# Dense matmuls without a reader between the small products of an experts stage

## What was changed

In `moe_tensor`, which runs three times: one dense matmul in the middle of each of the eight pooling groups (two per `pool(k)`), written to bank 4; three instead of two behind pooling; two ahead of each of the four groups of eight first-layer products; two ahead of the wait for Gelu's output; four instead of five ahead of the spreading back. That is 18 more in a stage, 54 in the kernel.

```diff
                     for t in range(4):
+                        if t == 2:
+                            keep_busy(pe, 4, 1)
                         at = (2 * k + q) * 2 * CH + t * 128
...
             mm.then_inc(sem("f_po"), 1)
 
-            keep_busy(pe, 7, 2)
+            keep_busy(pe, 7, 3)
             pe.wait_ge(sem("f_pm"), 2 * (f + 1))
...
             for n in range(B):
+                keep_busy(pe, 7, 2)
                 for r in range(B):
                     q = slice(r * C, (r + 1) * C)
...
+            keep_busy(pe, 7, 2)
             pe.wait_ge(sem("f_hT"), f + 1)
...
             mm.then_inc(sem("f_ot"), 1)
-            keep_busy(pe, 7, 5)
+            keep_busy(pe, 7, 4)
             pe.wait_ge(sem("f_bdl"), f + 1)
```

## The computation

```python
logits = jnp.einsum('bsd,ed->bse', x, gate_w) + gate_b
probs = jax.nn.softmax(logits, axis=1)
vals, idx = jax.lax.top_k(probs.transpose(0, 2, 1), K)
...
pooled = jnp.einsum('bked,bke->bed', gathered, topv)
ones = jnp.ones((E, Bn, 1), dtype=x.dtype)
h = jnp.concatenate([pooled.transpose(1, 0, 2), ones], axis=-1)
h = jax.nn.gelu(jnp.einsum('ebd,edh->ebh', h, weight1), approximate=False)
h = jnp.concatenate([h, ones], axis=-1)
out = jnp.einsum('ebh,eho->ebo', h, weight2)
...
outputs = outputs.at[jnp.arange(Bn)[:, None], flat_idx].add(weighted)
```

## Where the time went without the edit

| what | before |
|---|---|
| time, median of 3 runs | 614.7 us (612.15 to 614.9) |
| time of the profiled execution | 620.95 us |
| span of the profiled execution | 619.1 us |
| mean granted TensorE clock | 0.933 |
| TensorE matmul busy | 550.3 us (89%), 5429 matmuls |
| TensorE on the chain that ended last | 49% |
| dense matmuls of `keep_busy` (L572) | 118, busy 39.7 us |

### One profiled run, no edit

The page is one execution under the profiler, slowest core; times in us unless marked ns, Lnnn a source line. Parts: engine busy times, 40 slices in busy tenths (PEclk is TensorE's granted clock), DMA queues, the critical chain, the costliest instruction groups (busy, mean ns, idle before and its releaser), DMA issues.

```text
span 619.1 us, 12937 instructions
## 1 busy us (share of the span) xinstructions
PE 550.3 (89%) x5429; PEld 306.7 (50%) x5429; DVE 348.2 (56%) x624; ACT 310.3 (50%) x450; POOL 269.9 (44%) x226
## 2 busy tenths in 40 slices
PE   8789999999889889699988969995699977899986
PEld 3357667676644743533463646453132354555452
DVE  2667667677528734303856494569878560002873
ACT  6565666666548728137853682473143800004760
POOL 2048877777305089144320740610567751112420
PEclk9799999999979869699978989996799989999997
DMA  8500000000000003850000000069900288880003
GB/s 333 250 2 3 3 1 2 3 2 3 3 0 1 1 18 88 201 128 1 1 18 1 0 1 2 0 118 203 205 21 1 58 205 204 195 187 14 0 1 137
DMA packets 16329, 40.42 MB, mean 65 GB/s; under 512 B 2320, under 2 KB 7568, under 8 KB 15888
## 3 DMA queue, kind: packets, MB, share of 16 engines
q1 hardware_dynamic: 16272, 39.60, 25.0%
HBM read 9.53 MB, written 2.10 MB: 19 GB/s over the span
## 4 chain that ended last, share of the span: by engine, by line
PE 49%; DVE 17%; ACT 10%; POOL 9%; SPq 6%; issue 6%; DMA 2%; DVEq 0%; ACTq 0%; POOLq 0%
PE psum L187 7%; SPq L1574 6%; POOL arena L539 6%; PE psum L195 5%; PE psum L572 4%; POOL arena L547 3%; PE psum L869 3%; ACT rs L221 3%; PE psum L1262 3%; PE psum L1246 2%; PE psum L1609 2%; PE psum L331 2%; ACT sq L215 2%; DVE x_sb L816 1%; PE psum L977 1%
## 5 line engine op out<-in xcount | busy, mean ns | idle before, releaser
L539 POOL TENSOR_TENSOR arena<-arena,small 128x1024 f32<-128x1024 f32 x32 | 60.9, 1903 | 58.1 <-DVE small L505 58.1
L237 DVE TENSOR_TENSOR xn<-psum,rs 128x512 f32<-128x512 f32 x56 | 38.7, 691 | 71.5 <-ACT rs L223 71.0
L187 PE MATMUL psum<-x_sb,ep 128*128 128x512 f32 x128 | 67.8, 621 | 0.8 <-DMA x_sb<-in_x 0.8
L195 PE MATMUL psum<-sq,ep 128*128 128x512 f32 x128 | 66.2, 600 | 1.0 <-ACT sq L215 1.0
L1609 PE MATMUL psum<-arena,w_sb 128*32 128x512 f16 (+2 forms) x752 | 53.9, 386 | 10.6 <-DMA arena<-dft_sb 9.0
L215 ACT ACTIVATE sq<-psum 128x512 f32<-128x512 f32 x64 | 37.7, 588 | 49.3 <-PE psum L187 49.3
L500 DVE TENSOR_TENSOR arena<-psum,bias_nm 128x1024 f32<-128x1024 f32 x32 | 39.2, 1225 | 29.2 <-PE psum L331 29.2
L726 POOL TENSOR_TENSOR arena<-xn,arena 128x512 f16<-128x512 f32 x24 | 27.8, 1160 | 49.6 <-DVE arena L751 49.6
L442 ACT ACTIVATE arena<-arena 128x1024 f32<-128x1024 f32 x32 | 33.8, 1057 | 28.6 <-POOL arena L539 28.4
L221 ACT ACTIVATE rs<-psum,ep 128x512 f32<-128x512 f32 x64 | 43.7, 683 | 8.0 <-PE psum L195 7.8
L1609 PEld LDWEIGHTS psum<-arena,w_sb 128*32 128x32 f16 x752 | 29.5, 97 | 29.6 <-issue 10.5
(11 more groups left out here) (271 smaller groups left out, 1115.3 us busy)
## 6 DMA issues: line engine op xcount, KB each, us to landing
arena<-xn SPq DMA_DIRECT2D x16, 512.0 KB, 9.0
arena<-dft_sb SPq DMA_DIRECT2D x14, 268.0 KB, 5.3
lp<-in_late SPq DMA_DIRECT2D x1, 2706.5 KB, 17.0
arena<-xn SPq DMA_DIRECT2D x18, 130.0 KB, 2.4
arena<-dft_sb SPq DMA_DIRECT2D x7, 334.2 KB, 5.6
arena<-in_rel SPq DMA_DIRECT2D x1, 2048.0 KB, 11.3
out<-x_sb SPq DMA_DIRECT2D x4, 512.0 KB, 2.9
x_sb<-in_x SPq DMA_DIRECT2D x3, 512.0 KB, 6.4
```

The source lines that it names most:

```text
L187: nc.tensor.matmul(bank[j % 4], e_("centre"), ch(x_sb, j), start=True, stop=True).then_inc(sem("ln_cen"), 1)
L195: nc.tensor.matmul(bank[4 + j % 2], e_("mean32"), ch(sq, j % 2), start=True, stop=True).then_inc(sem("ln_var"), 1)
L539: nc.gpsimd.tensor_tensor(s, s, a_mx[:, 16 * (u % 4):16 * (u % 4) + 16].unsqueeze(2).to_broadcast([128, 16, N]), ALU.subtract).then_inc(se ...
```

## A guess before measuring

TensorE's serial chain of small products, priced by its clock, was taken to bound each experts stage: 3.7 us gained less 0.4, 1.7 and 0.3 leaves 1.3 a stage, 4 in all: 611.0 us, range 606.5 to 622.0.

## Measured

Slower: a run takes 1.4% more time than it did.

The changed kernel took 625.2 us, median of 4 runs (620.8 to 629.6), beside 614.8 us (612.2 to 617.5, 4 runs). The ratio is 1.0144, 95% interval 1.0094 to 1.0193: about 9 us slower.

A forecast was written before the change was run, and what follows sets the result against it.

The forecast's parts named there:

- the filled idle time in the pooling groups keeps the clock at 1.00: Last experts stage: five added dense matmuls fill TensorE's 1.64 us wait before L623, so its clock stays 1.00 instead of 0.50.
- the rest of a fallen tail shrinks by 3.7 us: From 600.9 to 610.8, 9.9 us with L685's first six: half of it saved, less about 1.2 for waits on other engines.
- this is what the kernel before pays, three times in each execution: The change acts once in each experts stage; the last stage's traced clock fall gives 1.3 us a stage, 4 us in all.
- 0.4 us in pooling: Pooling groups, each stage: two dense matmuls can push the fourth transpose back by 0.2 us, and the last adds 0.2.
- 2.0 us in the small products: Each stage: 1.7 us for eight dense matmuls between L658's first-layer products and 0.3 for the two ahead of L666.
- a clock that falls all the same at 626 us: Rival: clock falls at the same place, added matmuls cost some 4 us a stage; slower by over 0.5% was given 0.32.

## Afterwards

### Why the prediction missed

It forecast 611.0 us, faster by 0.6%, with a range up to 622.0; measured were 625.2 us and a slowdown of 1.4%. The tail, below, is the stretch of an experts stage from the start of the diagonal's product (L623, the reciprocal sums) to the start of the spreading (L685). The main cause: the executions that set the time of the kernel before mostly did not pay for the fall of the clock that the prediction read from one trace. As far as the runs show, it fell only briefly in their tails or not at all, so the change bought back little, and its dense matmuls between the small products were paid in full. With the clock at 1.00 the last tail took 6.42 us before the change and 9.50 us after. The price does not rest on a trace of the kernel before: in one batch the changed kernel took 624.9 us and the kernel with only its pooling part (the eight dense matmuls in the pooling groups and the one behind) 616.8 us, 8.1 us less, and their tails took 29.9 and 20.7 us in all.

**That the filled idle time in the pooling groups keeps the clock at 1.00: right.** In both traces of the changed kernel all three tails ran at 1.00. With only the pooling part it was 1.00, 1.00 and 0.89; with only the part between the small products 0.56, 0.53 and 0.54. It was not always enough: with the changed kernel's eight first-layer dense matmuls cut to 32 columns the clock fell late in all three tails (0.91, 0.82, 0.87).

**That the rest of a fallen tail shrinks by 3.7 us: right in size.** The fallen middle tail took 10.06 us before and 6.63 us with the pooling part alone, 3.4 us less. The forecast also counted in the spreading's first six products, 1.41 us at 0.50 and 0.77 at 1.00 in the last stage, which makes it 4.0.

**That this is what the kernel before pays, three times in each execution: wrong. This is the step that failed.** The prediction read a granted clock of 0.50 from one trace, whose execution took 620.95 us, and took the gain worked out from it off a median of 614.7 us. The gap of 6 us between the two was the warning, and it stood in the table of times. A second trace of the same kernel, 608.8 us long, had tails of 7.66, 7.65 and 6.42 us in place of 10.11, 10.06 and 9.79. Their sum is 8.2 us smaller, and the spans differ by 10.3 us. Over 29 executions the time went from 609.4 us at a mean clock of 0.953 to 624.3 us at 0.927. Only two executions of the kernel before have a trace, but the kernel with the pooling part alone bears the second one out for the others: all its tails were short (6.64, 6.63 and 7.42 us), and it was no faster (ratio 1.0009). Had the kernel before usually paid for the fall, this variant would have gained some 8 us, if its one trace stands for its other executions.

**The price: 0.4 us in pooling right, 2.0 us in the small products too small.** In the second and third stage the fourth transpose of the weights (L613) starts 0.2 us later and the pooled sums' product stands 0.2 us further behind the diagonal's, as forecast. For the small products the reading of the path was right, the size was not. At 1.00 the first layer's loop grew from 0.93 to 3.47 us, 2.5 us, where 1.7 was forecast for eight dense matmuls. A pair takes 0.54 us when small products stand on both sides of it, where two in a long run take 0.43, and eight small products by themselves take 0.33 us, where a quarter of the unbroken 0.93 is 0.23: together 0.2 us for each of the four groups. Ahead of the second layer 0.5 us was paid instead of 0.3. Taking one matmul from the five at the end gave 0.2 us (1.19 to 1.02 us), since VectorE's three steps last about 1.0 us there (0.36, 0.24 and 0.30 us and the gaps between them). So a tail costs 2.9 us more than with the pooling part alone (9.51 against 6.63).

**Left out: the first tail lost another 1.4 us.** It took 10.89 and 10.87 us in the two traces of the changed kernel, where the others took 9.51. In the timeline of VectorE in the first stage after the change the cast and the subtraction ahead of the spreading last 0.83 and 1.06 us, in the first trace of the kernel before 0.23 and 0.29. GpSimd prepares a later stage at that time, with operations on 448 columns (L1509, 1.99 us for two) that ran beside exactly these two steps. VectorE before, VectorE after, GpSimd after:

```profile
226.70 0.23 DVE L811 CAST small<-small 128x128 f16<-128x128 f32 x1
226.96 0.29 DVE L813 TENSOR_TENSOR small<-small 128x128 f16<-128x128 f32 x1
```

```profile
228.25 0.83 DVE L815 CAST small<-small 128x128 f16<-128x128 f32 x1
229.12 1.06 DVE L817 TENSOR_TENSOR small<-small 128x128 f16<-128x128 f32 x1
```

```profile
228.04 1.99 POOL L1509 TENSOR_TENSOR arena<-arena,lp 128x448 f32<-128x448 f32 x2
```

Before, the cast was over and the subtraction had begun, at 226.96, ahead of the start of those operations at 227.07. The other variants fall in line: the subtraction took 0.29 us with the pooling part alone and 0.31 us with the narrow eight, where it ran ahead of the operations on 448 columns, and 1.06 us with only the part between the small products and 1.17 us with the eight doubled, where it ran beside one of them. The Trainium skill, page "SBUF — State Buffer", section "SBUF: two separate sides", says that VectorE and GpSimd share one pair of ports, held by one of them for a whole instruction. The two long steps agree with it; no run here moved GpSimd's work to show it.

**The sum.** Against the second trace of the kernel before (608.8 us), the three tails are longer by 3.2, 1.9 and 3.1 us, 8.2 in all. Ahead of them, from the last token transpose to the fourth transpose of the weights, the stages take 11.57 us against 11.03, and twice 7.65 against 7.45: 0.9 in all. These 9 us are the size of the slowdown. The 9.9 us between the two spans (618.7 and 608.8) are no second proof of it: 2.3 us of them were there ahead of every edit, when the first stage's weight transposes began (209.34 and 207.05 us), so later stages gave some back. Where the clock did fall before the change, two tails gain 0.3 to 0.6 us and the first loses 0.8, together about nothing. The forecast rival, a clock that falls all the same at 626 us, gave nearly the measured time, but not by the measured cause: the clock did not fall.

**The rival that more instructions cost time wherever they stand** is not borne out. The pooling part and the part between the small products add nine matmuls a stage each; alone, the first gave a ratio of 1.0009 and the second 1.0383. The tails say the same: with the number of instructions kept and the eight cut to 32 columns, the last stage's first-layer loop took 1.91 us in place of 3.47, and the tails 26.5 us in all in place of 29.9, although the clock now fell late in them; with eight more at 512 columns the second and third tail rose by 1.72 us. The whole time of the narrow variant, 1.0171 of the kernel before, speaks for neither: if only columns counted, it should have come down to 1.003 to 1.008. Its tails and pooling explain 5.8 of its some 10 us against the trace of 608.8 us, and where the rest went stays open.

What stays open is why the clock held in one execution of the same code and fell in another. The Trainium skill, page "TensorE: Matmul & The Clock Gate", Part 1, says that the chip judges activity in windows that run free of the kernel, so that the same code meets them at another phase each time. The two traces of the kernel before agree with it (0.59 and 1.00 for the same last tail); no run controls the phase. Nor is it settled why other stages differ between executions. At 160 to 182 us, ahead of every edit, the mean clock was 0.84 and 1.00 in the two traces of the kernel before and 0.77 in both of the changed one. The first stage's weight transposes began at 207.1 and 208.7 us in the traces of the kernel before, and at 209.3 to 212.7 us in the six traces of changed kernels; no run shows whether that is chance. The two traces of the changed kernel differ by 5.9 us with equal tails.

### What to carry to other kernels

Compare the profiled execution's time with the median before building a sum on it: if it is 1% longer, as here, a fallen clock in its rows may be the exception, while a remedy for it is paid in every execution. Put dense matmuls where TensorE waits anyway, as in the pooling groups, which kept the clock at 1.00, 1.00 and 0.89 in the three tails for nothing measurable (1.0009); between products of a serial chain each costs its columns and the break around it. Test such a change part by part, since here one part held the clock and the other cost far more than it gave.

### What was not expected of the hardware

The same program's time on one core spread from 609.4 to 624.3 us among runs on one chip, with the granted clock going from 0.953 to 0.919. The same gap of 1.64 us was followed by a clock of 0.50 from 603 us to the end of the tail in one execution, and by none in another. With the part between the small products alone, the clock stood at 0.50 for the last 12.4 us of the last tail, although 18 dense matmuls ran there.
